# Sixty unread products on TensorE in three places of the preparation of an adaLN block

### What is the reference?

```python
# x: (16, 512, 512); c: (16, 512); six modulation rows per batch entry
mod = (silu(c) @ wmod).reshape(16, 6, 1, 512)
sa, ca, ga, sb, cb, gb = mod[:, 0], mod[:, 1], ..., mod[:, 5]      # ga, gb kept at least 0.25 from 0
h = layernorm(x) * (1 + ca) + sa
x = x + ga * attn(h)
h = layernorm(x) * (1 + cb) + sb
x = x + gb * ffn(h)

def attn(X):
    Q, K, V = split(layernorm(X, gamma, beta) @ W_in + b_in, 3)
    K, V = rotary(K, 256), rotary(V, 256)
    A = 0.5 * sum_over_rows(unit(K) * unit(V)) + 0.5
    return (A * Q) @ W_out + b_out + X

def ffn(x):
    hidden = fwht(silu(x @ W1.T) * (x @ W3.T))     # Walsh-Hadamard over 2048
    return hidden @ W2.T
```

### What was edited?

A helper `keep_busy(n)` makes n f16 products of 128x128 by 128x512 into the PSUM tile of the lin products, which nobody reads before it is next overwritten. It is called three times on TensorE: with 20 in slot 7 of the preparation, between the spreading of the third set of bounds and the mixing of the third quarter of W2, after a wait that the last modulation row has been read out of that tile; with 16 in slot 10, ahead of Q3; and with 24 behind the pass, ahead of the first gate product, after a wait for the scales of the hidden values (the last reader of that tile).

```diff
+            def keep_busy(n):
+                for k in range(n):
+                    pe.matmul(lin_ps[:], win[:, 0, 0, 0:P], win[:, 0, 0, 0:D], start=True, stop=True)
...
                 if j == 7:
                     spread_bounds(2)
+                    pe.wait_ge(mod_read, 6)
+                    keep_busy(20)
                     mix_w2(2, (0, 1))
                 if j == 8:
                     mix_w2(2, (2, 3))
...
                 if j == 14:
                     mix_w2(3)
+                if j == 10:
+                    keep_busy(16)
                 slot(j, None, 0)
+            pe.wait_ge(hid_scales, 1)
+            keep_busy(24)
             slot(0, 0, 1)
```

### What did one profiled run look like?

The page is one execution under the profiler, slowest core; times in us unless marked ns, Lnnn a source line. Parts: engine busy times, 40 slices in busy tenths (PEclk is TensorE's granted clock), DMA queues, the critical chain, the costliest instruction groups (busy, mean ns, idle before and its releaser), DMA issues.

```text
span 2840.4 us, 38062 instructions
## 1 busy us (share of the span) xinstructions
PE 2762.6 (97%) x12664; PEld 1257.1 (44%) x12664; DVE 1719.3 (61%) x4403; ACT 740.8 (26%) x1269; POOL 470.7 (17%) x526
## 2 busy tenths in 40 slices
PE   6769999999999999999999999999999999999999
PEld 2334444444444444444444444444444444444444
DVE  7767574664747466474756747475674747567411
ACT  5433322222222222222221222222122222212211
POOL 1202111121111112021121212112121211212011
PEclk8879999999999999999999999999999999999999
DMA  6423330211203021210302112030211203021110
GB/s 243 158 71 67 75 111 1 90 22 56 56 11 100 0 89 22 54 57 11 100 0 89 22 45 67 11 100 0 85 26 31 80 8 97 7 74 38 27 37 15
DMA packets 224679, 160.33 MB, mean 56 GB/s; under 512 B 175152, under 2 KB 176432, under 8 KB 221984
## 3 DMA queue, kind: packets, MB, share of 16 engines
q1 hardware_dynamic: 224544, 159.00, 20.0%
HBM read 83.27 MB, written 33.75 MB: 41 GB/s over the span
## 4 chain that ended last, share of the span: by engine, by line
PE 92%; DVE 4%; ACT 1%; issue 1%; DMA 1%; SPq 1%; POOL 0%; POOLq 0%; DVEq 0%; ACTq 0%
PE gate_ps L515 8%; PE lin_ps L517 8%; PE lin_ps L515 8%; PE gate_ps L516 8%; PE lin_ps L516 8%; PE gate_ps L517 8%; PE acc L540 8%; PE acc L542 8%; PE acc L541 8%; PE bank L515 7%; PE bank L516 7%; PE bank L517 7%; PE acc L508 0%; PE bank L558 0%; PE acc L509 0%
## 5 line engine op out<-in xcount | busy, mean ns | idle before, releaser
L1435 POOL TENSOR_TENSOR hl<-hid,hl 128x512 f16<-128x512 f32 x256 | 309.8, 1210 | 1866.3 <-ACT hl L1251 1866.3
L1035 DVE SCALAR_TENSOR_TENSOR hid<-lin_ps,u,hid 128x512 f32<-128x512 f32 x256 | 192.1, 750 | 492.8 <-PE lin_ps L517 450.2
L515 PE MATMUL gate_ps<-h2t,w 128*128 128x512 f16 x1024 | 388.7, 380 | 3.9 <-DMA w<-z1t 3.8
L540 PE MATMUL acc<-w2t,hl 128*128 128x512 f16 x1024 | 388.1, 379 | 1.2 <-POOL hl L1435 1.2
L516 PE MATMUL gate_ps<-h2t,w 128*128 128x512 f16 x1024 | 388.6, 379 | 0.0
L517 PE MATMUL gate_ps<-h2t,w 128*128 128x512 f16 x1024 | 388.6, 379 | 0.0
L515 PE MATMUL lin_ps<-h2t,w 128*128 128x512 f16 x1024 | 388.1, 379 | 0.0
L541 PE MATMUL acc<-w2t,hl 128*128 128x512 f16 x1024 | 388.1, 379 | 0.0
L517 PE MATMUL lin_ps<-h2t,w 128*128 128x512 f16 x1024 | 388.1, 379 | 0.0
L516 PE MATMUL lin_ps<-h2t,w 128*128 128x512 f16 x1024 | 388.1, 379 | 0.0
L542 PE MATMUL acc<-w2t,hl 128*128 128x512 f16 x1024 | 388.1, 379 | 0.0
(11 more groups left out here) (257 smaller groups left out, 3548.2 us busy)
## 6 DMA issues: line engine op xcount, KB each, us to landing
xa<-in_L_attn_X SPq DMA_DIRECT2D x16, 1024.0 KB, 5.8
x_rows<-xa SPq DMA_DIRECT2D x64, 256.0 KB, 2.2
xb<-x_rows SPq DMA_DIRECT2D x16, 1024.0 KB, 5.7
block_out<-xb SPq DMA_DIRECT2D x64, 256.0 KB, 2.0
ca<-mod_rows SPq DMA_DIRECT2D x32, 256.0 KB, 4.9
sa<-mod_rows SPq DMA_DIRECT2D x32, 256.0 KB, 5.4
w<-in_L_ffn_W SPq DMA_DIRECT2D x8, 1024.0 KB, 7.6
w<-in_L_wmod SPq DMA_DIRECT2D x6, 1024.0 KB, 7.4
```

The lines of the kernel that those rows point to most:

```text
L515: pe.matmul(ps, lh, rh, start=k == 0, stop=False)
L540: pe.matmul(acc[t][:], a[0], w[0], start=j == 0, stop=False)
L1035: dve.scalar_tensor_tensor(hid[:], lin_ps[:], u13[:, J + j:J + j + 1], hid[:], ALU.mult, ALU.mult).then_inc(hid_done, 1)
L1435: pool.tensor_tensor(hl[:, j % 2, 1], hid[:], hl[:, j % 2, 0], ALU.subtract).then_inc(lo_done, 1)
```

### How fast was the old version?

| | |
|---|---|
| median of 3 runs | 2840.79 us (2840.53 to 2842.35) |
| the profiled execution: its own time, its span | 2842.16 us, 2840.4 us |
| mean granted clock of TensorE | 0.987 |
| TensorE matmul busy | 2762.6 us (97%) |
| VectorE, ScalarE, GpSimd busy | 1719.3, 740.8, 470.7 us |
| TensorE's share of the chain that ended last | 92% |

### What was expected?

TensorE has no idle time from about 250 us, so delays to its steady work reach the end in full. Terms: -1.3 + 2.8 - 0.4 + 5.2 = +6.3 us, giving 2847.1 us, range 2843.8 to 2849.0.

### Faster or slower?

The edit hardly moved the run time (+0.23%).

| | before | after |
|---|---|---|
| median, 18 runs each | 2840.41 us (2838.74 to 2843.92) | 2846.68 us (2844.89 to 2850.63) |
| the profiled execution: its own time, its span | 2842.16 us, 2840.4 us | 2847.62 us, 2845.8 us |
| TensorE matmul busy | 2762.6 us | 2776.2 us |
| mean granted clock | 0.987 | 0.989 |

The ratio is 1.0023 with a 95% interval of 1.0016 to 1.0030: the change makes the kernel 6.3 us slower by the medians. TensorE is busy 13.6 us longer: the sixty added products are busy for 7.26 + 3.62 + 5.34 = 16.2 us, and the rest of its work 2.6 us less.

What follows compares the result with a forecast made beforehand.

Steps and rivals of the forecast that it cites:

- The main term: Ahead of the first gate product: TensorE has no idle time there, so twenty-four products add 24 x 0.215 = 5.2 us.
- the two terms of slot 10: Sixteen products ahead of Q3: O0 starts 2.8 us later, and O0, still mostly at half clock, gets 0.4 us back.
- The slack taken up: Slot 10, between Q3 and O0: VectorE's next step had 0.6 us of slack against Q3's 3.4 us delay.
- The term for what O0 gets back by the clock: Slot 10: pause before O0 shrinks only from 4.75 to about 4.4 us, O0 stays mostly slow, 0.4 us back.
- The doubt: Slot 7: the pause left behind the twenty may drop the clock again, so 1.3 us gain counted, not 1.6 us.
- The way to the other side: Slot 7 gains up to 3 us, O0 runs wholly at full clock, 2.5 us less: about 2843.3 us, no slower.

### Why was the prediction right in time and mechanism, and which terms were off?

It said 2847.1 us, 6.3 us more, as a sum of four terms: 1.3 us gained in slot 7, 2.8 us lost and 0.4 us got back in slot 10, and 5.2 us lost ahead of the first gate product. Measured were 2846.68 us and 6.3 us more (ratio 1.0023, 1.0016 to 1.0030). The main term was right. That the sum fits to 0.1 us is in part luck: the two terms of slot 10 were both off, and the stretches of the profiles add to -1.4 + 3.1 - 0.9 + 5.2 = 6.0 us. The bound of 0.2%, which the prediction put just below its time, lies inside the interval, so these runs don't settle on which side of it the kernel is.

**The main cause: the twenty-four products stand on the path.** The step was that TensorE goes from the last product of W2's mixing straight to the first gate product, that the scales awaited there are ready about 9 us earlier, and that all work behind waits for the lin products. Alone in the kernel the twenty-four cost 5.3 us (2846.30 us against 2841.01 us, ratio 1.0019, 1.0010 to 1.0028); forty-eight there cost 10.6 us (2851.67 us against 2841.10 us); the change without them took 2841.19 us against 2841.10 us. In the trace they run 0.216 us apart with no idle time before, and put the gate product off by 5.18 us; the forecast was 5.2 us. There was no wait at that point for products to fill. The real wait, 3.8 us for turned W1 and W3 blocks, ends some 17 us after the first gate product. It hangs on the lin products itself, through their reader on VectorE, the statistics and copies that VectorE makes next, and the transposing transfer, so it moves with them and stays 3.8 us.

**The sixteen ahead of Q3.** Q3 is the last of the attention's Q pieces, O0 the first of its output pieces, which TensorE makes next. The step was that Q3 had no slack, that ScalarE's value of Q3 and its copies behind it would carry the delay to O0 with 0.6 us taken up on the way, and that the pause before O0 would hardly shrink. In the profile after O0 starts 3.27 us later, of which 0.2 us was there when the sixteen began (151.61 against 151.39 us); the pause is 4.35 us against 4.75 us. The slack taken up was 0.4 us, not 0.6 us: VectorE's copies begin 1.20 us behind ScalarE's before (155.54 and 156.74 us) and 0.81 us after (159.20 and 160.01 us). Behind Q3 instead of ahead of it the same sixteen made the kernel 3.4 us faster than before (ratio 0.9988, 0.9979 to 0.9997), since they fill the pause and O0 then takes 2.79 us instead of 5.32 us. The term for what O0 gets back by the clock was too small: 0.4 us forecast, 0.9 us in the profile after and 1.1 us with the sixteen alone. With 2.9 to 3.1 us for O0's start, the sixteen cost 1.8 to 2.2 us by the traces and 1.7 us by the times (ratio 1.0004, 0.9995 to 1.0013), where 2.4 us were forecast.

**The twenty in slot 7.** The step was a gain of 1.6 us if the clock is still up when the mixing of W2's third quarter begins, counted as 1.3 us as it may have dropped. The profile after shows 1.4 us in the first two mixing products, less than 1.6 us because the second of them already ended at full clock before the change. The profile with the twenty alone shows 1.5 us up to the reader of the next attention piece, V3, and the times with the twenty alone 2.5 us, with a ratio (0.9992, 0.9983 to 1.0001) that doesn't rule out no gain. The doubt was right, and for a reason that the prediction had not worked out: in the profile of the change without the twenty-four the clock was up as the twenty began and stayed up, so they were over in 4.49 us, the clock fell in the pause of 4.67 us behind them, and the stretch from the mixing to V3's reader took 9.35 us instead of 7.74 us. By the Trainium skill, "TensorE: Matmul & The Clock Gate", section "What's actually happening", the stretch over which activity is judged runs freely and is not restarted by the kernel, so that the change of level falls on other points from run to run. The traces agree that it falls on other points, and don't show why. In three profiled executions the twenty took 7.26 us (granted clock 0.50 for the first 5.5 us), 6.18 us (1.00, then 0.50 from about 115.7 to 118.8 us, then 1.00) and 4.49 us (1.00 throughout).

**The way to the other side.** The prediction's strongest other outcome was a gain of up to 3 us in slot 7 together with an O0 wholly at full clock, for 2843.3 us. O0 wholly at full clock did not come about, as the pause before it stayed. It was reached only by moving the sixteen behind Q3, where O0 took 2.8 us instead of 5.3 us.

**What stays open.** The three parts measured alone add to -2.5 + 1.7 + 5.3 = 4.5 us, less than the 6.3 us of the whole, but each has an interval of about 2.5 us to either side. With the first two together at 0.1 us and the third at 5.3 us the sum is 5.4 us. The two profiled executions differ by 5.4 us at the end and by 4.6 us behind the wait for the turned weights (219.72 and 224.33 us). The other 0.8 us lies within what executions differ by from there to the end: 2620.55 to 2621.92 us in eight profiles, with the same program behind that point in all of them. The 5.4 us are themselves a sum in which differences not shown to be of the change stand beside the costs: 1.36 us more ahead of the first added product, and 2.9 us less in the mixing of the last quarter of W2 (6.95 us against 9.87 us).

### What carries over to other kernels?

Products that only keep TensorE busy are free only inside a wait, and a wait belongs to one place in program order. Ask for each place whether the row behind it has idle time in brackets. Without it, every product there puts off what follows by 0.216 us, and if others wait for that, most or all of it reaches the end (5.18 of 5.18 us ahead of the gate product, about 2.9 of 3.4 us ahead of Q3). Put them inside the wait, behind the last work that others wait for (behind Q3 a gain of 3.4 us, ahead of Q3 a loss of 1.7 us by the medians, with the same sixteen). Their number is hard to choose where the clock differs between executions: twenty took 7.26 us with most of them at half clock and 4.49 us at full clock, and then left a pause in which the clock fell. A number that covers both was not tried.

### What did the runs show of the hardware that was not expected?

- A pause of 3.04 us behind the twenty products left the granted clock up for the next products (a row of two f32 records takes 1.10 us, against 2.04 us at half clock), one of 4.67 us did not, and behind 4.35 us before O0 the clock was still up at O0's first product in two executions (0.38 us) and down in a third (0.58 us).
- The same filler of twenty products took 7.26, 6.18 and 4.49 us, by the granted clock during it; the mixing of the last quarter of W2, with the same wait of 13.2 us before the bounds products ahead of it, took 6.94 to 9.87 us in eight profiled executions, and TensorE reached the first of the three places 4.1 us apart (112.41 to 116.47 us) with nothing added ahead. Such spreads are as large as the effects of the first two parts, so times alone hardly resolve those.
